# Holding back the embedding gathers of a product-interaction MLP until a few turns before their transposes

**Profile.** How to read it: one execution, slowest core, us unless ns; L and a number is a source line. 1 busy time by engine, 2 the same in 40 slices (tenths; PEclk the granted TensorE clock), 3 DMA queues, 4 the chain that set the end, 5 groups by cost and what they waited for, 6 DMA issues and landing times.

```text
span 580.8 us, 6190 instructions
## 1 busy us (share of the span) xinstructions
PE 451.6 (78%) x2047; PEld 372.5 (64%) x2047; DVE 347.8 (60%) x816; ACT 266.2 (46%) x438; POOL 212.4 (37%) x215
## 2 busy tenths in 40 slices
PE   8230051696699469987993999589999999999996
PEld 8120041574588258875882888278888888888885
DVE  3130042688687258973883797278889889446432
ACT  2120043567544354854472466153885874343321
POOL 5777773657607711872376027610000000000000
PEclk9675565868789659996997899589999999999999
DMA  7663334728626434763374456345553654764700
GB/s 168 168 165 27 26 39 138 203 47 236 153 66 169 51 105 126 226 164 75 95 200 114 148 151 164 79 118 156 168 179 120 205 173 129 262 176 132 246 25 1
DMA packets 28896, 78.30 MB, mean 135 GB/s; under 512 B 7840, under 2 KB 7848, under 8 KB 28864
## 3 DMA queue, kind: packets, MB, share of 16 engines
q1 hardware_dynamic: 22208, 71.07, 38.0%
q0 software_dynamic: 6656, 6.83, 11.9%
HBM read 77.87 MB, written 0.00 MB: 134 GB/s over the span
## 4 chain that ended last, share of the span: by engine, by line
PE 55%; issue 15%; another core or an unknown queue 12%; ACT 12%; DVE 5%; DMA 1%; SPq 0%; ACTq 0%
PE acc L386 16%; PE acc L387 16%; PE acc L370 16%; ACT w_hi L421 5%; PE side L337 5%; ACT pair_u L436 3%; ACT pair_v L440 2%; DVE w_lo L502 2%; PE side L324 1%; DMA w_raw<-in_L_rec_w_dram 1%; DVE tail L546 1%; ACT gram L450 1%; DVE pair_u L520 1%; DVE square L541 1%
## 5 line engine op out<-in xcount | busy, mean ns | idle before, releaser
L386 PE MATMUL acc<-w_hi,x_hi 128*128 128x502 f32 (+3 forms) x512 | 216.2, 422 | 77.9 <-issue 59.9
L290 POOL DMA_INDIRECT z<-in_L_rec_emb_tables_dram,idx x208 | 211.4, 1016 | 166.9 <-PE side L324 88.5
L387 PE MATMUL acc<-w_lo,x_hi 128*128 128x502 f32 (+3 forms) x512 | 210.2, 410 | 2.3 <-issue 2.0
L502 DVE TENSOR_TENSOR w_lo<-w_raw,w_hi 128x500 fp32r<-128x500 f32 (+2 forms) x230 | 170.3, 786 | 58.0 <-ACT w_hi L421 53.2
L386 PEld LDWEIGHTS acc<-w_hi,x_hi 128*128 128x128 f32 (+1 forms) x512 | 103.5, 202 | 102.4 <-issue 82.8
L421 ACT CAST w_hi<-w_raw 128x1002 fp32r<-128x1002 f32 (+1 forms) x139 | 139.2, 1028 | 60.5 <-PE acc L370 40.4
L370 PE MATMUL acc<-w_hi,x_lo 128*128 128x502 f32 (+3 forms) x512 | 150.1, 402 | 11.5 <-issue 11.1
L370 PEld LDWEIGHTS acc<-w_hi,x_lo 128*128 128x128 f32 (+1 forms) x512 | 100.6, 197 | 33.5 <-issue 12.4
L387 PEld LDWEIGHTS acc<-w_lo,x_hi 128*128 128x128 f32 (+1 forms) x512 | 103.3, 202 | 24.5 <-issue 5.6
L426 ACT CAST x_hi<-side 128x512 fp32r<-128x512 f32 (+2 forms) x32 | 16.2, 506 | 149.4 <-issue 58.7
L509 DVE TENSOR_TENSOR x_lo<-side,x_hi 128x512 fp32r<-128x512 f32 (+2 forms) x32 | 18.9, 590 | 107.0 <-issue 88.4
(11 more groups left out here) (34 smaller groups left out, 90.0 us busy)
## 6 DMA issues: line engine op xcount, KB each, us to landing
w_raw<-in_L_rec_w_dram SPq DMA_DIRECT2D x131, 501.0 KB
z<-in_L_rec_emb_tables_dram,idx POOLq DMA_INDIRECT x208
w_raw<-in_L_rec_w_dram SPq DMA_DIRECT2D x8, 250.5 KB
w2b<-in_L_rec_w_dram SPq DMA_DIRECT2D x1, 501.0 KB
w2b<-in_L_rec_w_dram SPq DMA_DIRECT2D x1, 500.0 KB
w_raw<-in_L_rec_w_dram SPq DMA_DIRECT2D x8, 50.9 KB
w_raw<-in_L_rec_w_dram SPq DMA_DIRECT2D x8, 19.6 KB
w_raw<-in_L_rec_b_dram SPq DMA_DIRECT2D x8, 3.9 KB
```

The lines of the kernel that those rows point to most:

```text
L290: pool.indirect_dma_start(out=z[:, t % 2, K * f:K * (f + 1)], out_offset=None, in_=emb_rows, in_offset=bass.IndirectOffsetOnAxis(ap=idx[:, ...
L386: nc.tensor.matmul(o, hi, wh, start=k == 0, stop=False)
L387: nc.tensor.matmul(o, hi, wl, start=False, stop=False)
L502: last = nc.vector.tensor_tensor(w_lo[0:rows, slot, at], w_raw[0:rows, m % RAW, at], w_hi[0:rows, slot, at], ALU.subtract)
```

**Starting point.**

| | before |
|---|---|
| median of 3 runs | 583.75 us (582.78 to 585.93) |
| profiled execution | 582.59 us, span 580.8 us |
| mean granted TensorE clock | 0.853 of full |
| TensorE busy | 451.6 us (78%) |
| VectorE, ScalarE busy | 347.8 us (60%), 266.2 us (46%) |
| GpSimd busy | 212.4 us (37%), 208 gathers, 5.1 to 379.1 us |
| DMA | 78.30 MB, mean 135 GB/s |

**Computes.**

```python
sparse_embed = emb_tables[field_idx[None, :], x_sparse]      # [1024, 26, 64]
z = sparse_embed.reshape(B, N_FIELDS * K)
gram = jnp.einsum('bik,bjk->bij', sparse_embed, sparse_embed)
inner = gram[:, iu, ju]                                      # 325 pairs
dnn_in = jnp.concatenate([x_dense, z, inner], axis=-1)       # [1024, 2002]
h = jax.nn.relu(dnn_in @ w1 + b1)
out = jax.nn.sigmoid(h @ w2 + b2)
```

**Modification.** Before each gather GpSimd now also waits until a number of turns is done: the turn after which the batch is transposed, less 7 for tile 0 or 9 for the others, plus one for every two blocks of two fields within the batch. Where that number isn't positive there is no wait. For tile 0 only the last batch waits (turn 2); the batches of tile 1 begin at 1, 4, 8 and 10 turns done, those of tile 2 at 15, 15, 18 and 19, those of tile 7 at 83, 85, 87 and 89.

```diff
+    AHEAD = (7, 9)
...
                     if t >= 2:
                         pool.wait_ge(transposed, count("TX", ("T", t - 2, q)))
                     for f in range(2 * first, 2 * (first + n)):
+
+                        turn = int(PLAN[t][0][q]) - AHEAD[t > 0] + (f // 2 - first) // 2
+                        if turn > 0:
+                            pool.wait_ge(w_used, turn)
                         pool.indirect_dma_start(
                             out=z[:, t % 2, K * f:K * (f + 1)], out_offset=None, in_=emb_rows,
                             in_offset=bass.IndirectOffsetOnAxis(ap=idx[:, t, f:f + 1], axis=0),
                         ).then_inc(gathered[t % 2][q], 16)
```

**Forecast.** The prediction took silences, not arithmetic, to bound the kernel where the change acts, with gathers holding engines up. Its sum was 583.75 - 31 + 11 = 564 us, taken as 562 us, 80% range 535 to 592.

**Effect.** Change in run time: -5.4%.

| | before | after |
|---|---|---|
| median of all executions | 585.32 us (10) | 554.97 us (10) |
| ratio of the faster executions | 1 | 0.946, 95% interval 0.941 to 0.950 |
| profiled execution | 582.59 us, span 580.8 us | 557.58 us, span 555.8 us |
| mean granted TensorE clock | 0.853 | 0.883 |
| GpSimd, gathers | 208, 5.1 to 379.1 us | 208, 5.1 to 407.9 us |

The kernel takes 5.4% less time. TensorE is busy as long as before (449.6 us, 451.6 before); 23 of the 25 us between the two spans are idle time of TensorE that has gone.

The account below looks back on a forecast made before the run.

Parts of the forecast that it names:

- Silences bound the kernel, not arithmetic: Where the change acts, waits with nothing visible bound the kernel: 45.85 us from 32.54, later 10.49, 11.78 and 11.81 us.
- Gathers hold up something an engine needs, perhaps its next instructions: In 40 to 80 us TensorE works 0.88 us, GpSimd 30.24; gathers were taken to delay something small an engine needs.
- The first long silence ends near 47 us, when GpSimd falls quiet after its 32nd gather: In turn 2 GpSimd stops after gather 32, near 46 us; the silence then ends near 47 instead of 78 us.
- the 31 us of the sum: Time saved at the first long silence by its ending near 47 instead of 78 us: minus 31 us.
- One more silence of about 11 us: Tile 1's 20 remaining gathers (25 us) run among working turns and may make one more silence: plus 11 us.
- The later silences stay: Later bursts of 26 gathers stay as long as before, so their silences were left in.
- both terms of the sum: Minus 31 us for the shortened first long silence, plus 11 us for one new silence at tile 1's gathers.
- Data arrive in time: Nine turns of about 3 us are 27 us, a batch of eight gathers takes 10, so data should arrive in time.
- The rival that the prediction named: Long silence lasts without gathers behind it, moved gathers add 11.8 us: 595.5 us; slower by over 0.5% had chance 0.18.

**Why the prediction was right.**

**The main cause.** While GpSimd issues indirect gathers, and for 2 to 9 us afterwards, the increments by which TensorE tells that its work is done arrive late, up to 33.8 us in the kernel before as recorded (and 44.6 us by when ScalarE goes on); everyone who waits for TensorE then stands still. With no tie to turns but a wait for the data to land after every batch, and so 8 gathers or fewer in nearly every train (gathers that start less than 3 us apart), none was over 2.3 us late and the kernel took 522 us instead of 585. Gathers that ran ahead freely lay beside the first turns: beside the first 104 gathers (136 us) TensorE started 132 layer matmuls. Held back until a number of turns is done (tied to turns), the same number of gathers took the same time with 187 matmuls beside them. That these first turns suffer most because the engines there wait for each other's fresh results is argued, not measured. Over the whole kernel TensorE did 590 instead of 527 matmuls inside the 275 us of gathers, 19 us' worth; a higher rate outside gave the rest of the 25 us.

**Step by step.** "Silences bound the kernel, not arithmetic" held. With the rows of tiles 2 to 7 brought by plain transfers instead of gathers, the kernel took 505 us (issued by SyncE) and 512 us (issued by GpSimd), and behind the first two tiles no increment of TensorE was late. So neither small transfers nor GpSimd's queue as such hold them. What holds them comes with the gathers: their indirect form, or the scattered rows that they read (the plain transfers read rows that follow each other, and no run had plain transfers of scattered rows). Both kernels ran once, and bring other rows than the reference picks.

"Gathers hold up something an engine needs, perhaps its next instructions": the first half held, the guess did not. What is held is TensorE's finished increments: 43 of 235 recorded changes over 1 us late before, none of 441 from ScalarE and VectorE. The Trainium skill ("Runtime: NRT & Kernel Launch", Instruction fetch mechanics) says that a sequencer fetches its next block of code while it runs the current one, mostly hidden. The trace agrees as far as it shows: in the kernel before the one instruction packet between 20 and 80 us lies at 40.7 us, and the silence went on until 78 us. In the 512 us kernel a silence of 57.1 us, from 21.8 us on, had no instruction packet in it at all. The Trainium skill's "DMA: Bandwidth & Descriptors" (SWDGE vs HWDGE vs iDMA) puts direct and indirect transfers from GpSimd on one path, with descriptors that GpSimd writes. By that alone the plain ones would have held increments too; the run at 512 us decides otherwise.

"The first long silence ends near 47 us, when GpSimd falls quiet after its 32nd gather": right in kind, and sooner than said. In the changed kernel the silence began earlier, at 18.9 us with the first batch's transposes instead of 33.8 us with the second's. Up to there both kernels issue the same gathers, so nothing shows this to be the ties' work. The held increment kept the turn count at zero, so the tie held GpSimd already after its 22nd gather, at 32.8 us, and the silence ended at 34.9 us. The premise wasn't quite what the kernel before shows, though: there the silence ended at 78.4 us with GpSimd gathering on until 89.9 us, after four increments that had come one at a time. Quiet lets increments out, but it isn't the only thing that does. The tie also works back on what triggers it: late counts stop the gathers, and that lets the counts out. Tile 1's first transposes moved from 120 to 72 us, more than the 31 us of the sum.

"One more silence of about 11 us": there was one of 11.4 us at 73 us. "The later silences stay": in sum nearly so (395 and 403 matmuls beside the last 104 gathers), but they moved. The lead was 48 us at tile 1's first transposes, 27 at tile 2's, 41 at tile 4's and tile 6's, 25 at tile 7's and at the end. So both terms of the sum were too small: the first gain was 48 us where it had 31, and 23 us were lost again where it had 11. The two errors, 17 and 12 us, nearly cancelled; that the 562 us lay 7 us from the measured 555 is partly luck. "Data arrive in time" held: the last gather of every batch was issued at least 14 us before the batch's transposes, except for tile 0's first batch (6.5 us), which no tie touches.

**What the ties give: a pause in the gathers, or a better place for them?** Both, as far as the runs tell. Pauses alone: with no ties, waiting once per tile for the landing (2.5 us) gained 1.5%; 10 us more of pause gained 2.2%. Place: the same ties four turns earlier gained 2.7% instead of 5.4%, but that changed the trains as well (22, 34 and 22 gathers first, instead of 22, 30 and 26). Ties on the first two tiles alone gained 0.9%, since tile 2's gathers followed at once and made a train of 56 with a silence of 35.7 us beside it; ties on the later tiles alone took 577 us against 585, but its four executions spread from 562 to 585 us, so they may be worth much of the gain or little. How much of the 5.4% belongs to each part was not separated further.

**The rival that the prediction named** (the long silence stays without gathers behind it, 595 us) did not come: in the changed kernel the silence ended 2.1 us after the gather at which GpSimd stopped. It was not empty: in the 512 us kernel the increment took 8.5 us more after the last gather was over.

**What to carry to other kernels.**

Where an engine waits for TensorE and nothing visible ends the wait, compare when the semaphore changed with when TensorE finished; if they differ by several us and GpSimd is gathering, suspect the gathers, and try the kernel with them cut short. Keep indirect gathers in short groups and let each land before the next (8 at most, here 522 against 585 us), and look for a place beside work that needs few fresh results of TensorE (argued here, and not shown by itself). A hold placed on one part of a stream of gathers can just move the long train (a hold on the first two tiles alone gained 0.9%); look at all the trains before and after.

**What the runs showed of the hardware that was not expected.**

- TensorE's semaphore increments are delayed beside GpSimd's indirect gathers (0.94 us each, a gap of 0.30 us), by up to 33.8 us as recorded in the kernel before and 56.5 us in the one whose later rows came by plain transfers of GpSimd; ScalarE's were never over 1 us late in any of the ten traces, VectorE's three times, by at most 3.3 us. Released increments came 0.076 us apart behind a train; amid the long train of the kernel before they came 11 to 16 us apart.
- Long trains go with long delays. With a wait for landing after each batch (trains of 8 or fewer but for two of 14) the worst was 2.3 us; in each of the nine kernels with trains of 22 to 66 gathers it was 16.0 us or more.
- It outlasts the train: release came 2.1 us (changed kernel), 7.1 us (landing once per tile, with new gathers in the last 4.6 us) and 8.5 us (plain rows for the later tiles) after the last gather of a train was over.
- Plain transfers of the same size from GpSimd (0.54 us each) or from SyncE delayed none of 260 and 256 increments. Whether the indirect form or the scattered rows make the difference, and by what inside the chip, no run here shows.
